# Twenty TensorE products of the first x tile behind the twenty products of zeros at the start of a Mamba and feed-forward kernel

## The diff under test

Behind the 20 products of zeros, `WARM` 0 now waits until the first tile of x (128 tokens) has landed and then multiplies two 128x128 halves of that tile, 20 times, into the same PSUM bank. The `LN2` transposes follow as before. `WARM` 1 and 2 are unchanged.

```diff
-WARM, WARM_AGAIN = 20, 4
+WARM, WARM_ON_X, WARM_AGAIN = 20, 20, 4
...
                 elif name == "WARM":
 
                     pe.wait_ge(warm_tile_made, 1)
-                    for t in range(WARM if i == 0 else WARM_AGAIN):
-                        pe.matmul(yT[:, 0:P], DELTA[:, 0, 0:P], DELTA[:, 0, 0:P], start=True, stop=True)
+                    if i == 0:
+                        for t in range(WARM):
+                            pe.matmul(yT[:, 0:P], DELTA[:, 0, 0:P], DELTA[:, 0, 0:P], start=True, stop=True)
+                        pe.wait_ge(first_x_in[0], 16)
+                        for t in range(WARM_ON_X):
+                            pe.matmul(yT[:, 0:P], X_first[:, 0, 0:P], X_first[:, 0, P:2 * P], start=True, stop=True)
+                    else:
+                        for t in range(WARM_AGAIN):
+                            pe.matmul(yT[:, 0:P], DELTA[:, 0, 0:P], DELTA[:, 0, 0:P], start=True, stop=True)
```

## The computation

```python
def reference(x, ...):                      # x: 32 x 512 x 256, float32
    xn = layernorm(x)
    return x + attn(xn) + ffn(xn)

def attn(x):                                # a Mamba block
    xz = layernorm(x) * g + b @ W_in        # 256 -> 2 x 512 channels: xi, z
    xc = silu(causal_conv(xi, 4 taps) + conv_b)
    dt, B, C = split(xc @ W_xp)             # 16 + 16 + 16
    delta = softplus(dt @ W_dt + dt_bias)
    # for each step: h = h * exp(delta * A) + delta * xc * B;  y = sum(h * C)
    return ((y + xc * D_skip) * silu(z)) @ W_out + x

def ffn(x):                                 # 256 -> 768 -> 256, int32 weights times 1/127
    return (silu(x @ Wg.T) * (x @ Wu.T)) @ Wd.T
```

## Where the time went without the edit

| what | value |
|---|---|
| median of three runs | 490.36 us (489.16 to 490.6) |
| span of the profiled execution, slowest core (core 0) | 487.4 us |
| spans of cores 1 to 7 | 486.1, 483.5, 484.6, 484.2, 484.5, 487.3, 485.3 us |
| mean granted TensorE clock, cores 0 to 7 | 0.866, 0.869, 0.929, 0.923, 0.922, 0.927, 0.922, 0.927 |
| busy, core 0 | TensorE (PE) 455.1 us, VectorE (DVE) 454.4, GpSimd (POOL) 430.7, ScalarE (ACT) 371.2 |
| chain that ended last, core 0 | PE 51%, DVE 14%, POOL 13%, issue 11%, ACT 9%, DMA 1% |

### One profiled run, no edit

The page is one execution under the profiler, slowest core; times in us unless marked ns, Lnnn a source line. Parts: engine busy times, 40 slices in busy tenths (PEclk is TensorE's granted clock), DMA queues, the critical chain, the costliest instruction groups (busy, mean ns, idle before and its releaser), DMA issues.

```text
span 487.4 us, 6350 instructions; the slowest of 8 cores (483.5 to 487.4 us)
## 1 busy us (share of the span) xinstructions
PE 455.1 (93%) x2184; PEld 328.2 (67%) x2184; DVE 454.4 (93%) x362; ACT 371.2 (76%) x549; POOL 430.7 (88%) x185
## 2 busy tenths in 40 slices
PE   7989979999999998989799887999999999999997
PEld 6436756676568876576457755767657886667885
DVE  4668999899999999999999999999899999999994
ACT  3799998779996689599699687779898664675530
POOL 2307999999899999969899999999989999999991
PEclk9888886888888889999999999888888888888889
DMA  7768301001585511001398510100393902000001
GB/s 183 253 144 311 135 0 44 1 0 45 142 252 178 184 43 45 0 2 43 88 235 255 180 44 1 44 1 0 67 260 100 327 25 67 0 0 1 2 0 44
DMA packets 21120, 45.64 MB, mean 94 GB/s; under 512 B 1744, under 2 KB 11856, under 8 KB 21088
## 3 DMA queue, kind: packets, MB, share of 16 engines
q1 hardware_dynamic: 20800, 44.98, 31.1%
q10 hardware_dynamic: 288, 0.26, 0.2%
HBM read 39.99 MB, written 5.24 MB: 93 GB/s over the span
## 4 chain that ended last, share of the span: by engine, by line
PE 51%; DVE 14%; POOL 13%; issue 11%; ACT 9%; DMA 1%; DVEq 0%; SPq 0%; POOLq 0%; ACTq 0%
PE y_du L724 15%; PE general L583 12%; PE general L590 12%; POOL h L1232 9%; DVE h L1136 8%; POOL h L1245 3%; PE general L623 3%; PE general L612 3%; DVE drive L1106 3%; ACT L750 3%; PE general L636 2%; ACT decay L940 2%; ACT decay_p L940 2%; DVE CPRE L1023 1%; PE general L665 1%
## 5 line engine op out<-in xcount | busy, mean ns | idle before, releaser
L1232 POOL TENSOR_TENSOR h<-h,BC 128x1024 f32<-128x1024 f32 (+1 forms) x110 | 296.0, 2715 | 11.3 <-DVE h L1136 11.3
L724 PEld LDWEIGHTS y_du<-eye,h 128*128 128x128 f32 x1024 | 132.0, 153 | 38.9 <-issue 22.3
L724 PE MATMUL y_du<-eye,h 128*128 128x128 f32 x1024 | 147.7, 299 | 8.6 <-POOL h L1232 6.0
L1136 DVE TENSOR_TENSOR_SCAN h<-decay,drive 128x1024 f32<-128x1024 f32 x66 | 150.3, 2277 | 1.9 <-DVE drive L1106 0.6
L1136 DVE TENSOR_TENSOR_SCAN h<-decay_p,h 128x1024 f32<-128x1024 f32 x60 | 136.4, 2274 | 3.7 <-issue 2.0
L940 ACT ACTIVATE decay_p<-DELTA,negA 128x511 f32<-128x511 f32 x120 | 77.8, 680 | 33.3 <-DVE h L1136 32.9
L940 ACT ACTIVATE decay<-DELTA,negA 128x511 f32<-128x511 f32 x136 | 89.7, 711 | 0.7 <-DVE h L1136 0.6
L1106 DVE TENSOR_TENSOR drive<-y_du,BC 128x1024 f32<-128x1024 f32 x66 | 80.4, 1219 | 2.3 <-ACT y_du L890 1.5
L750 ACT ACT_TABLE_LOAD x50 | 64.2, 1283 | 2.5 <-PEq L1313 1.7
L1245 POOL TENSOR_TENSOR h<-YGT,BC 128x1024 f32<-128x1024 f32 x26 | 61.3, 2367 | 0.0
L583 PE MATMUL general<-XNT,W_u 128*128 128x512 f32 x96 | 52.1, 678 | 3.1 <-DVE HG L1039 3.0
(11 more groups left out here) (104 smaller groups left out, 447.8 us busy)
## 6 DMA issues: line engine op xcount, KB each, us to landing
BC<-rows_out SPq DMA_DIRECT2D x60, 512.0 KB, 7.5
XHT<-out SPq DMA_DIRECT2D x4, 512.0 KB, 3.8
out<-XHT SPq DMA_DIRECT2D x8, 256.0 KB, 2.2
CPRE<-x SPq DMA_DIRECT2D x3, 512.0 KB, 10.1
out<-CPRE SPq DMA_DIRECT2D x3, 512.0 KB, 2.9
W_in<-w_in SPq DMA_DIRECT2D x2, 512.0 KB, 9.4
rows_out<-xp_rows SPq DMA_DIRECT2D x8, 128.0 KB, 3.5
HG<-w_gate SPq DMA_DIRECT2D x1, 768.0 KB, 9.3
```

The costliest lines, as they stand in the source:

```text
L724: last = pe.matmul(yT[:, t * P:(t + 1) * P], h[:, (STEPS * b + s) % H_RING, j, t * P:(t + 1) * P], eye[:, :], is_transpose=True, start=(pa ...
L1136: nc.vector.tensor_tensor_scan(h[:, g % H_RING, :, :].rearrange("p a b -> p (a b)"), decayed.rearrange("p a b -> p (a b)"), driven.rearran ...
L1232: nc.gpsimd.tensor_tensor(hs, hs, BC[:, n + 1 - steps:n + 1, 2:2 + states, :], ALU.mult).then_inc(weighted, steps)
```

## Measured

The edit cost 0.63% of the run time.

With the 20 products of x the kernel takes 493.72 us (median of nine runs, 492.42 to 494.21) against 490.51 us before (nine runs beside them, 489.16 to 492.15): ratio 1.0063, 95% interval 1.0053 to 1.0073, about 3.1 us slower by the ratio, which leaves out the one slow run of the nine. The profiled execution spans 490.5 us (core 4), against 487.4 us before.

The account below looks back on a forecast made before the run. The prediction took the layer norm on VectorE and GpSimd to bound the front of row 0. Products leave TensorE 3.5 us late, some comes back, XI is 2.9 us late: 490.4 + 2.9 = 493.3 us, between 490.9 and 495.6.

Parts of the forecast that it names:

- The step on the free wait for x: Front of row 0: the first x tile has landed by 3.95 us, so the new wait costs nothing; products start at 7.86.
- The price of the products: TensorE, front of row 0: 40 records at 109 ns, 4.4 us; engine free at about 12.2 us, 3.5 us late.
- The part given back: Transposes to XI: with all four tiles ready, the way shrinks from 2.16 us to about 1.55 us.
- The lateness of XI: First projection, front of row 0: XI starts at about 13.8 us, 2.9 us late.
- That all of the lateness reaches the end: Behind XI: scan, loads of B and C and everything else hang on it, so 2.9 us carries to the end.
- The clock: At XI: core 3 should regain 1.7 us lost at half clock; against it, the fall to 0.81 could come earlier.
- The way to end on the other side: Slowest core regains 1.7 us lost at half clock, 1.2 us remains, 491.6 us; chances 0.06 faster, 0.17 within 0.3%.

## Afterwards

### Why the prediction was right, and what its sum left out

**The main cause.** The 20 added products occupy TensorE for 4.5 us (7.26 to 11.75 us on core 0), while only 0.9 us of idle time stood there between the products of zeros and the transposes of the layer norm's output (0 to 1.3 us by core). The transposes and the first projection behind them (XI) start late: XI at 13.70 us on the mean of eight cores against 10.53. This lateness reaches the end of the kernel: 3.2 us in the front, 3.1 us in the time. The loss does not need data in the products: with 40 products of zeros and none of x the kernel took 494.22 us, ratio 1.0077, with XI 3.2 us late as well. It does not need added products either: with TensorE idle behind the products of zeros until XI was 1.8 us late the loss was 1.8 us (ratio 1.0037, 1.0023 to 1.0051), though a part of that can come from clock 0.50, which four cores then had in XI. With 20 of zeros and 40 of x XI was 8.7 us late and the loss 9.7 us. And with 10 products of zeros and 10 of x, where the wait and the data are in but no time is added, the ratio was 1.0003.

**The step on the free wait for x held.** The forecast was that the first x tile is there long before the products of zeros end. On core 4 the products of x followed those of zeros without a recorded idle time, at 7.57 us, while VectorE had read its first tiles at 3.62 us.

**The price of the products held.** Forecast: 40 records at 109 ns, 4.4 us. Measured: 4.49 us on core 0, with its clock falling at the very end of them. On the eight cores their 40 records take 4.63 to 4.65 us, the length of the last record included.

**The part given back held in its mechanism, and its number by some luck.** The forecast was that the way from the transposes to XI shrinks from 2.16 to about 1.55 us, as all four tiles are ready. Its two terms, 0.7 us for four transposes and half of ScalarE's 1.45 us, add up to 1.43 and not 1.55. On core 0 the chain took 1.48 us: 0.54 for four transposes, 0.79 for ScalarE and 0.15 between the instructions, which the sum did not name. Counted from the first record of the transposes, which overlaps the last products, it is 1.66 us (12.04 to 13.70 us on core 4).

**The lateness of XI held on the mean, less on one core.** 2.9 us were forecast from core 0; the mean over cores was 3.2 us, core 0 itself 2.3 us. The spread comes from the products of zeros: their 40 records took 6.16 to 7.38 us by core, and everything behind them moves along. Their pace nearly doubles at another moment on each core: on core 0 of the changed kernel from 6 records between 3 and 4 us to 11 in the next microsecond, on core 3 from 7 between 4 and 5 us to 12 between 6 and 7. The granted clock reads 1.00 throughout, so the trace doesn't show what sets that moment.

**That all of the lateness reaches the end held roughly.** In the profiled executions behind the change and its variants losses of 0.1 to 9.7 us go with 0.2 to 8.7 us of lateness. It isn't exact: the change measured a second time lost 2.2 us where XI was 3.5 us late.

**The clock was left out of the sum, and so came out right by result more than by argument.** Both effects that the prediction named but left out of its sum came about. On core 3, which had run XI's first eight records in 5.37 us at half clock after an idle stretch, they took 4.46 us now: the products filled the stretch. And the clock fell to 0.81 earlier, which took most of that back: the next eight records went from 3.60 to 4.38 us, so that all sixteen took 8.67 us where they had taken 8.81. Core 3 in the changed kernel, TensorE by stretch:

```profile
10.00:12.00 2.00, 2.00 (x20) 1.00 0.96 267
12.00:14.00 2.00, 1.57 (x13) 0.87 1.03 341
14.00:16.00 2.00, 2.00 (x4) 0.81 1.06 306
```

On core 0 XI lasted 8.67 us (13.23 to 21.90) in place of 7.25 us, 1.4 us more than the sum had, so that XI ended 3.7 us late. By the first drive of the scan it was 3.4 us (33.24 against 29.83), since core 0 had reached 0.81 before that point in the kernel before as well; by the end 3.0 us. The rest was given back somewhere behind. One candidate shows: the stretch of 0.81 that began earlier also ended earlier. Core 0 before, and then after:

```profile
170.00:175.00 5.00, 5.00 (x26) 0.81 0.00 0
175.00:180.00 5.00, 5.00 (x30) 0.87 0.20 72
```

```profile
165.00:170.00 5.00, 5.00 (x24) 0.81 0.73 242
170.00:175.00 5.00, 5.00 (x22) 0.89 0.01 3
```

That this is what gave the time back is argued and not shown, and it isn't the only difference: core 0 was at 0.50 for a few microseconds in the stretch from 70 to 85 us before, and from 42 to 45 us after. What is shown is the net: 10 products of x in place of 10 of zeros brought 0.81 forward into XI on some of the cores at a ratio of 1.0003 (0.9990 to 1.0016), and 40 products of zeros, with XI at full clock almost to its end on every core, were no faster than 20 of zeros and 20 of x.

**The way to end on the other side didn't open.** It asked that the slowest core be one that had lost 1.7 us at half clock and gets it back, for 491.6 us. No run with the change took less than 491.77 us. Cores 3 and 5 lost the half clock but got back only 0.1 to 0.2 us over all of XI (8.81 and 8.83 to 8.67 us), since it now ran at 0.81. The slowest cores of the profiled execution after are 4, 5 and 0 (490.5, 490.4 and 490.4 us), all with XI late by 2.3 to 3.2 us.

### What to carry to other kernels

Work that is added to an engine only to keep its clock up is free up to the moment when the next real instruction could start, and delays that instruction from there on: here 4.5 us of products cost 3.1 us. Read that moment from what ends the idle time ahead of the next stage (here 0.90 us for VectorE), and size the filler from the core on which it takes longest (7.38 us here, where the shortest took 6.16). A clock that falls earlier in the front need not cost at the end what it costs there; price it by a run in which only the data changes. In this front, which nothing hides, microseconds of lateness passed to the end about one for one.

### What was not expected of the hardware

- When the clock falls to 0.81 goes with the operands more than with the count of products. With 20 products of x behind 20 of zeros core 0 fell at about 11.5 us; with 40 products of zeros it fell at about 20.5 us, inside XI, and no core before 19.8; with 10 of zeros and 10 of x core 4 fell at about 6.6 us, during those of x. The Trainium skill, "TensorE: Matmul & The Clock Gate", Part 1, "Seeing it yourself", tells of a current limit that takes the clock to 13/16 (0.81) and that all-zero operands don't trip; the execution with 40 of zeros agrees. By that rule 40 products of zeros would leave XI at full clock and its two stages shorter than with products of x, and they were (7.15 against 8.67 us on core 0); the time of the kernel did not follow.
- It isn't the whole story. With 20 products of zeros and 4 of x core 4 fell at about 6.5 us, while it multiplied zeros and 2 us ahead of its first product of x, and core 5 at 6.65 us, 0.4 us ahead of its own. Core 4, timeline and then the stretch:

```profile
1.09 7.63 PE L705 MATMUL y_du<-DELTA 128*128 128x128 f32 x40 [1.09 <-DVE DELTA L1160]
8.54 1.24 PE L708 MATMUL y_du<-h 128*128 128x128 f32 x8
```

```profile
6.00:8.00 2.00, 2.00 (x15) 0.86 0.98 253
```

  In the other direction, cores 6 and 7 of the changed kernel took their 20 products of x and all of XI at 1.00. What makes the clock fall on one core and not on the other is open.
- The same section of the Trainium skill has that limit act on a whole die. Here the measurement decides otherwise. In the kernel before, core 0 stood at 0.81 from 18 to 20 us, and core 3 of the same die at 1.00, as its stretch of TensorE shows (PEclk is the third number from the end):

```profile
18.00:20.00 2.00, 2.00 (x9) 1.00 0.45 160
20.00:60.00 40.00, 33.10 (x161) 1.00 0.60 191
```

  From 20 to 60 us core 0 was granted 0.81 on average.
- In the profiled execution of the changed kernel cores went in pairs: the mean granted clocks of cores 0 and 1 were 0.874 and 0.873, of 2 and 3 0.927 and 0.932, of 4 and 5 0.876 and 0.872, of 6 and 7 0.930 and 0.930.
